# Three stages of a fused eight-layer kernel: an output norm moved into the next batch, state-space norms reordered on whole banks, and a ternary MLP whose products cross the batch boundary

## The edit

Ternary MLP: TensorE's stream is written out by hand; the last two second products of a batch run behind the first and second of the first products of the next one, and on VectorE the input statistics come first, the output is taken after two remainders, and the last remainder comes behind that of x. State space: `place` copies whole PSUM banks (both halves of the heads at once) out of three pairs of banks in turn, the norms stand at other levels, GpSimd's adds to x and its skip products come later, a filler matmul stands before the transposes of the next batch, and TensorE's loop over the batches is written out. Angular attention: the output's normalisation runs in the next batch after its third key_values, and the adds to x come behind that batch's heads.

```diff
@@ -838,13 +837,12 @@
             def body(i, before, more):
-
-                if before:
-                    take_output(i - 1)
+                if more:
+                    a.statistics(eng, i + 1)
                 rest_of_h(i, 0)
                 rest_of_h(i, 1)
-                if more:
-                    a.statistics(eng, i + 1)
+                if before:
+                    take_output(i - 1)
                 rest_of_h(i, 2)
@@ -854,10 +852,11 @@
                     z.normalise(eng, i - 1, source)
-                for f in range(5, FT):
+                for f in range(5, FT - 1):
                     rest_of_h(i, f)
...
                     rest_of_x(i + 1)
+                rest_of_h(i, FT - 1)
 
@@ -941,21 +940,32 @@
 
-            def body(i, more):
+            def body(i, before, more):
                 eng.wait_ge(x_ready, i * EC + EC)
-                for f in range(FT + AHEAD):
-                    if f == FT // 2:
-                        eng.wait_ge(w_ready, 2)
-                    if f < FT:
-                        first_product(i, f)
-                    if f == FT - 2 and more:
-                        a.tensor(eng, i + 1)
-                    if f == AHEAD:
-                        eng.wait_ge(w_ready, 4)
-                        eng.wait_ge(o_taken, i * 2 + 2)
-                    if f >= AHEAD:
-                        mm = second_product(i, f - AHEAD)
-                mm.then_inc(o_psum, 1)
+                first_product(i, 0)
+                if before:
+                    second_product(i - 1, FT - 2)
+                first_product(i, 1)
+                if before:
+                    second_product(i - 1, FT - 1).then_inc(o_psum, 1)
+                first_product(i, 2)
+                first_product(i, 3)
+                eng.wait_ge(o_taken, i * 2 + 2)
+                eng.wait_ge(w_ready, 3)
+                second_product(i, 0)
+                eng.wait_ge(w_ready, 2)
+                first_product(i, 4)
+                second_product(i, 1)
+                first_product(i, 5)
+                if more:
+                    a.tensor(eng, i + 1)
+                second_product(i, 2)
+                first_product(i, 6)
+                eng.wait_ge(act_ready, i * FT + FT - HB)
+                first_product(i, 7)
+                eng.wait_ge(w_ready, 4)
+                for f in range(3, FT - 2):
+                    second_product(i, f)
 
@@ -964,7 +974,12 @@
             eng.wait_ge(w_ready, 1)
-            each_batch(eng, body)
+            body(0, False, True)
+            with eng.Fori(1, NB - 1) as i:
+                body(i, True, True)
+            body(NB - 1, True, False)
+            second_product(NB - 1, FT - 2)
+            second_product(NB - 1, FT - 1).then_inc(o_psum, 1)
 
@@ -1159,6 +1174,7 @@
         Y = [psY, psL[0:2]]
+        level_banks = [psL[0:2], psL[2:4], psY]
         const = s.sem(tag + "const")
@@ -1291,14 +1307,16 @@
 
-            def place(i, L, k):
+            def place(i, L):
                 m = 1 << L
                 mask = w["masks"][:, L * 32:(L + 1) * 32].bitcast(mybir.dt.uint32)
-                mask = mask.rearrange("p (j m) -> p j m", m=m).unsqueeze(1).to_broadcast([P, 8, 32 // m, m])
-                wait_apart(g, eng, l_psum, i * 12 + 2 * L + k + 1)
+                mask = mask.rearrange("p (j m) -> p j m", m=m).unsqueeze(1).to_broadcast([P, 16, 32 // m, m])
+                wait_apart(g, eng, l_psum, i * 12 + 2 * L + 2)
+                if L:
+                    wait_apart(g, eng, placed, i * 12 + 2 * L)
                 for b in range(2):
-                    out = SD[:, b, 2 * k:2 * k + 2, :, :].rearrange("p a q (j e m) -> p (a q) j e m", e=2, m=m)
-                    data = psL[2 * k + b][:, 0:256].rearrange("p (a j m) -> p a j m", a=8, m=m)
+                    out = SD[:, b, :, :, :].rearrange("p a q (j e m) -> p (a q) j e m", e=2, m=m)
+                    data = level_banks[L % 3][b][:, :].rearrange("p (a j m) -> p a j m", a=16, m=m)
                     ve.copy_predicated(out[:, :, :, 1, :], mask, data).then_inc(placed, 1)
@@ -1334,14 +1352,14 @@
                         update(i, L, k)
-                        place(i, L - 1, k)
+                    place(i, L - 1)
                     if before and L == 1:
...
                         z.statistics(eng, i - 1, source, moved, 0)
-                    if before and L == 2:
+                    if more and L == 2:
+                        a.statistics(eng, i + 1)
+                    if before and L == 3:
                         z.normalise(eng, i - 1, source)
-                    if more and L == 3:
-                        a.statistics(eng, i + 1)
                     if more and L == 4:
@@ -1424,17 +1442,14 @@
                         update(i, L, k)
-                    if before and L == 1:
+                    if before and L == 2:
                         z.invert(eng, i - 1)
-                    if before and L == 3:
-                        z.add(eng, i - 1, 0, 2)
                     if more and L == 3:
                         a.gpsimd(eng, i + 1)
-                    if before and L == 4:
-                        z.add(eng, i - 1, 2, TT)
-                    if L >= 5:
-                        weight_skip(i, 2 * (L - 5))
-                        weight_skip(i, 2 * (L - 5) + 1)
+                    if before and L in (4, 5):
+                        z.add(eng, i - 1, 2 * (L - 4), 2 * (L - 3))
+                for p in range(NPAIR):
+                    weight_skip(i, p)
                 if more:
@@ -1592,23 +1607,24 @@
                     eng.wait_ge(b_ready, i * 12 + 2 * (L - 1) + k + 1)
-                    eng.wait_ge(placed, i * 24 + 4 * (L - 1) + 2 * k + 2)
+                if L >= 3:
+                    eng.wait_ge(placed, i * 12 + 2 * (L - 3) + 2)
                 wait_apart(g, eng, c_ready, i * 14 + 2 * L + k + 1)
...
                     for q in range(TT):
-                        at = ((p % 2) * TT + q) * 32
+                        at = (p * TT + q) * 32
                         for b in range(2):
...
                                 late = Ct[r, p, t:t + DS].rearrange("p (j e m) -> p j e m", e=2, m=m)[:, :, 1, :]
-                                mm = te.matmul(psL[2 * k + b][hf * DS:(hf + 1) * DS, at:at + 32], Bt[r, p, t:t + DS],
+                                mm = te.matmul(level_banks[L % 3][b][hf * DS:(hf + 1) * DS, at:at + 32], Bt[r, p, t:t + DS],
                                                late, start=True, stop=True, skip_group_check=True)
...
                 eng.wait_ge(b_ready, i * 12 + 12)
-                eng.wait_ge(placed, i * 24 + 24)
+                eng.wait_ge(placed, i * 12 + 12)
                 for q in range(TT):
@@ -1684,6 +1700,8 @@
                         if more:
+                            eng.wait_ge(placed, i * 12 + 6)
+                            keep_busy(1)
                             turn_rows(i + 1)
@@ -1729,7 +1747,8 @@
                 rows(front(0, C + p), C + p, 1536 + p * P)
-            each_batch(eng, body)
+            for i in range(NB):
+                body(i, i < NB - 1)
 
@@ -2529,9 +2548,14 @@
 
-            def body(i, ahead, more):
+            def source(t):
+                return o[:, t, :]
+
+            def body(i, before, ahead, more):
                 for n in range(1, N):
                     key_values(i, n)
+                    if before and n == 2:
+                        z.normalise(eng, i - 1, source)
                     if n >= 3:
@@ -2541,10 +2565,10 @@
                 if more:
-                    z.vector(eng, i, lambda t: o[:, t, :], o_ready, TT)
+                    z.statistics(eng, i, source, o_ready, TT)
                 else:
                     g.ahead_vector(eng)
-                    g.end_vector(eng, lambda t: o[:, t, :], o_ready, TT)
+                    g.end_vector(eng, source, o_ready, TT)
 
@@ -2555,11 +2579,11 @@
             first_values(0)
-            body(0, True, True)
+            body(0, False, True, True)
             with eng.Fori(1, NB - 2) as i:
-                body(i, True, True)
-            body(NB - 2, False, True)
-            body(NB - 1, False, False)
+                body(i, True, True, True)
+            body(NB - 2, True, False, True)
+            body(NB - 1, True, False, False)
 
@@ -2588,10 +2612,11 @@
                     a.gpsimd(eng, i + 2)
+                if before:
+                    z.add(eng, i - 1, 0, TT)
                 if more:
                     rest_of_rounded(i + 1, 0)
-                if more:
-                    z.gpsimd(eng, i)
+                    z.invert(eng, i)
                 else:
@@ -2599,10 +2624,11 @@
             rest_of_rounded(0, 0)
-            with eng.Fori(0, NB - 2) as i:
-                body(i, True, True)
-            body(NB - 2, False, True)
-            body(NB - 1, False, False)
+            body(0, False, True, True)
+            with eng.Fori(1, NB - 2) as i:
```

(12 more changed lines are left out.)

## The program it belongs to

```python
# ternary MLP (sub-layer 2); _ternary(w) = clip(round(w / mean|w|), -1, 1)
h = gelu(x @ _ternary(W1).T + b1, approximate=False)      # 256 -> 1024
out = h @ _ternary(W2).T + b2                             # 1024 -> 256

# state space (sub-layer 3): 8 heads, state 64, head width 64
dA = exp(A * dt); dB = B_proj * dt
h = dA_t * h + dB_t * x_t                                 # a scan over 512 steps
y_t = einsum('bns,bnsd->bnd', C_t, h)
out = ((y + D * x_heads) * silu(z)) @ W_out.T

# angular attention (sub-layer 7): 16 heads of 64
cos_KV = cumsum(cos_k * V); sin_KV = cumsum(sin_k * V)
heads = (cos_q * cos_KV + sin_q * sin_KV) / (cos_q * cos_K + sin_q * sin_K + EPS)
out = einsum('deh,bthe->btd', W_O, heads)
```

## The kernel as it stood

| | before |
|---|---|
| median of 3 runs | 2411.12 us (2408.37 to 2411.16) |
| the profiled execution | 2415.68 us, span 2414.0 us |
| TensorE busy | 2175.8 us (90%) |
| VectorE busy | 1712.4 us (71%) |
| ScalarE busy | 1057.8 us (44%) |
| GpSimd busy | 963.8 us (40%) |
| mean granted TensorE clock | 0.954 |

### Profiler output for the unedited kernel

The page is one execution under the profiler, slowest core; times in us unless marked ns, Lnnn a source line. Parts: engine busy times, 40 slices in busy tenths (PEclk is TensorE's granted clock), DMA queues, the critical chain, the costliest instruction groups (busy, mean ns, idle before and its releaser), DMA issues. The chain is left out here.

```text
span 2414.0 us, 55160 instructions
## 1 busy us (share of the span) xinstructions
PE 2175.8 (90%) x20916; PEld 1487.9 (62%) x20916; DVE 1712.4 (71%) x3765; ACT 1057.8 (44%) x1655; POOL 963.8 (40%) x849
## 2 busy tenths in 40 slices
PE   7998888899999999988889999979899999989995
PEld 5776777466656665666544544547566666666663
DVE  4666777667887788768868878779655555546887
ACT  3444554444333433325356666655233333333331
POOL 0211223545654564553412223234566555550111
PEclk9998898999999999989989999989999999999998
DMA  4001000000000000000000000010100000000000
GB/s 133 1 0 52 1 0 14 2 2 3 3 2 2 2 2 2 2 3 22 13 1 1 0 0 0 1 40 1 35 1 0 0 0 0 0 1 9 17 17 26
DMA packets 21603, 24.88 MB, mean 10 GB/s; under 512 B 3649, under 2 KB 20033, under 8 KB 21185
## 3 DMA queue, kind: packets, MB, share of 16 engines
q1 hardware_dynamic: 21440, 22.50, 2.9%
HBM read 18.30 MB, written 4.19 MB: 9 GB/s over the span
## 5 line engine op out<-in xcount | busy, mean ns | idle before, releaser
L2038 DVE TENSOR_SCALAR l_wts<-l_psS,l_k_norm 128x384 f32<-128x384 f32 (+3 forms) x512 | 242.9, 544 | 73.9 <-PE l_psS L2308 73.5
L200 POOL TENSOR_TENSOR out_rs<-out_ve,minus_half 128x4 f32<-128x4 f32 x64 | 70.7, 1104 | 476.8 <-DVE out_ve L185 476.7
L1544 PE MATMUL l_psT<-l_xnT,arena 128*128 128x512 f32 x512 | 233.7, 604 | 0.0
L2573 POOL TENSOR_TENSOR l_kv_lo<-l_kv,l_kv_hi 128x1024 fp32r<-128x1024 f32 x64 | 152.1, 2381 | 121.3 <-ACT l_kv_hi L2623 121.3
L125 POOL TENSOR_TENSOR in_rs<-in_ve,minus_half 128x4 f32<-128x4 f32 x64 | 73.6, 1150 | 263.9 <-DVE in_ve L112 263.8
L2197 ACT ACTIVATE l_wts<-l_wts,l_decay 128x1280 f32<-128x1280 f32 x128 | 166.3, 1360 | 6.8 <-DVE l_wts L2038 6.8
L1544 PEld LDWEIGHTS l_psT<-l_xnT,arena 128*128 128x128 f32 x512 | 95.1, 192 | 106.9 <-issue 93.6
L2104 POOL TENSOR_SCALAR_AFFINE_SELECT l_wts<-l_wts 128x512 f32<-128x512 f32 (+1 forms) x93 | 70.6, 789 | 186.7 <-ACT l_wts L2197 186.7
L207 POOL TENSOR_TENSOR x<-x,l_out_y 128x256 f32 (+1 forms) x172 | 129.3, 781 | 29.5 <-DVE l_out_y L191 29.5
L1605 PEld LDWEIGHTS l_psL<-l_Ct,l_Bt 64*64 64x64 f32 x6144 | 102.0, 136 | 55.6 <-issue 51.8
L2623 ACT CAST l_kv_hi<-l_kv 128x1024 fp32r<-128x1024 f32 x64 | 67.0, 1046 | 150.6 <-DVE l_kv L2496 149.9
(11 more groups left out here) (316 smaller groups left out, 5380.0 us busy)
## 6 DMA issues: line engine op xcount, KB each, us to landing
x<-x_dram SPq DMA_DIRECT2D x8, 512.0 KB, 7.2
arena<-l_W_dram SPq DMA_DIRECT2D x4, 1024.0 KB, 9.3
out_dram<-x SPq DMA_DIRECT2D x8, 512.0 KB, 2.9
arena<-l_W_in_dram SPq DMA_DIRECT2D x1, 2056.0 KB, 8.3
arena<-l_W_V_dram SPq DMA_DIRECT2D x1, 1024.0 KB, 5.8
arena<-l_W_O_dram SPq DMA_DIRECT2D x1, 1024.0 KB, 7.7
arena<-l_Wq_dram SPq DMA_DIRECT2D x2, 256.0 KB, 3.5
arena<-l_Wk_dram SPq DMA_DIRECT2D x2, 256.0 KB, 4.0
```

The costliest lines, as they stand in the source:

```text
L1544: mm = te.matmul(ps[:, :], w["W_in"][:, c, cols:cols + P], xnT[:, c, 1:T + 1], start=c == 0, stop=c == EC - 1)
L2038: ins = ve.tensor_scalar(wts[:, f, 4 * par + k, cols(t)], psS[n % RING][:, T_COL[t][0] - first:T_COL[t][0] - first + T_COL[t][1]], k_norm[ ...
L2573: nc.gpsimd.tensor_tensor(kv_lo[t % 3][:, half, :, :], kv[n % 2][:, :, :], kv_hi[t % 3][:, half, :, :].bitcast(F32), ALU.subtract).then_in ...
```

## Expected

TensorE was taken to set the pace where the change acts, its waits being the price to win back. Ternary MLP 25, angular attention 10 and state space 10 us sum to 45: 2411 - 45 = 2366 us, 8 in 10 between 2348 and 2386.

## Timing with the edit

The edit saved 0.79% of the run time.

The kernel now takes 2392.57 us (median of 4 runs, 2390.71 to 2394.47) against 2411.14 us of the kernel before on the same chip: ratio 0.9921, 95% interval 0.9905 to 0.9937. It is faster, by 18.6 us, and lies above the forecast range of 2348 to 2386 us.

The account below looks back on a forecast made before the run.

Parts of the forecast that it names:

- two second products inside the next batch: Ternary MLP, batch end: remainders of h get more time; about 20 us of waits and 11 us of slow matmuls can go.
- about 0.7 us of new waits a batch: Ternary MLP: a new wait for x, as VectorE has nearly TensorE's work in a batch; 31 - 6 = 25 us.
- the normalisation then stands before the first weighing and takes the rest: Angular attention: of the 13.3 us of TensorE's waits for kv, 10 us are won; the moved normalisation takes the rest.
- is not what TensorE waits for most: State space: whole-bank copies relieve VectorE, which TensorE mostly does not wait for; the part's total was 10 us.
- the loop's stall has one size: State space, near batch start: 10.0 us of "issue" waits; 5 counted for writing out the loop, the jump's part left open.
- GpSimd's updates of Bt: State space: they cost 7.3 us; with the adds to x behind the fourth and fifth level, 6 us counted as won.
- the filler: State space: the added filler matmul takes about 1 us back.
- The way to a slower kernel: State space: straight-line code stalls TensorE's stream each half level, 12 x 1.25 us in 7 batches, 105 us; slower: chance 0.04.

## Review

### Why the prediction was wrong

Faster was right, but of the forecast 45 us 18.6 came. The main cause: the whole net gain is that of the ternary MLP, whose stage fell from 180.1 to 161.4 us, and the two other parts, from which 10 us each were expected, gave nothing net, the state space 680.0 to 678.7 us and the angular attention with what follows 700.4 to 701.4 us. By these spans the forecast is short by 6.3 us in the ternary MLP, 8.8 us in the state space and 11.0 us in the angular attention.

**Ternary MLP: mechanism right, one term too small.** The step was that two second products inside the next batch would end the waits for the remainders of h, with the slow matmuls behind them, and that about 0.7 us of new waits a batch would come: 25 us. The waits went, and so did the slow matmuls: the same work is busy 11.4 us less, at a granted clock of 0.97 instead of 0.89. The mis-sized term is the wait that stays: the forecast left about 9 us, 2.9 of the old 22.9 and 6 of new ones, and 16.1 us remained, since a batch now waits up to 1.1 us for the remainder of x and 0.6 us for the output to be taken (10.9 us in all), and the first batch once 5.2 us, where it had waited 3.3. All of them end with VectorE. 18.7 us came.

**Angular attention: the step that failed is "the normalisation then stands before the first weighing and takes the rest".** The forecast counted 10 us net. The wait for kv did go, from 13.3 to 1.1 us. But the normalisation was priced as in its old place, 2.22 us for four, and in the new one it runs beside two GpSimd subtractions of 4.73 us together and takes 5.08 us. TensorE's wait for the first weighing rose from 6.5 to 25.7 us. With those two subtractions cut to a sixteenth, the four normalisations, still in the new place, took 1.38 us, the wait fell to 6.5 us and the kernel to 2365.9 us. The same cut shortened this part of the program by 29.6 us here and by only 10.2 us in the kernel before (one execution). So it is the company, not the place, that took the gain back.

The Trainium skill, page "SBUF — State Buffer", section "Who interferes with whom", says that VectorE's tensor_scalar, which the normalisation is, can run in a mode that needs a port pair shared with GpSimd, and that whichever of the two issues first keeps the pair for its whole instruction while the other is blocked. The trace agrees: in one batch GpSimd's first subtraction starts at 1923.69, ahead of the first normalisation at 1924.13, the longest of the four normalisations takes 2.46 us, about one subtraction (2.35 us), and the four end at 1929.21, just after the second subtraction at 1928.42. That it is a port that the two share is not shown by a row.

**State space: the steps that failed are that VectorE "is not what TensorE waits for most" and that the loop's stall has one size.** The forecast counted 6 us for GpSimd's updates of Bt, 5 for the loop written out and 1 lost to the filler, and nothing for new waits. The old waits went: the 7.3 us for the updates are gone, and waits without a releaser fell from 10.5 to 3.4 us. But 24.7 us of waits came that the kernel before did not have, 16.3 for VectorE's Ct and 8.4 for its copies into SD, and TensorE's idle time in the stage only fell from 51 to 49 us.

The loop's stall was seen, and left open whether the jump back causes it. The runs settle it for six of the eight waits: 6 jumps, 6 stalls, and no wait of that size in the written-out stream; the other two, 2.1 us together, stood behind the loop. But the forecast took the stall as fixed at 1.25 us. It is not: with the new ternary MLP in the program and the state space untouched, the stalls were 2.3 us (14.0 us in 6), the same matmuls were busy 639.1 us instead of 628.8, and the stage grew from 680.0 to 697.5 us. That kernel is 0.36% slower than the kernel before although its ternary stage gains 18.8 us. The full change with the loop put back takes 708.4 us in the stage and 2430.9 us in all. So beside the new ternary MLP the state-space part does bring about 18.8 us (697.5 to 678.7), and nearly all of it makes up for a loss of 17.5 us that the ternary part brought along.

Why the stall grew isn't shown: no run moved the loop by itself, and that its place in the code sets the length, as the sequencer fetches code anew after the jump, is argued. The Trainium skill, page "Runtime: NRT & Kernel Launch", section "Instruction fetch mechanics", says that a taken branch to code outside the fetched window has to wait for that code. The trace agrees as far as it goes: one wait without a releaser behind every jump back, though only 111 matmuls into the iteration in the kernel before and 5 with the longer ternary MLP.

In the written-out stream the new order of the norms, the adds to x and the skip products is worth 16.4 us (the stage took 695.1 us with the old one); the whole-bank copies changed the stage by little more than the scatter (674.6 without, 678.7 with them). These parts were undone one at a time, in the full change, and don't add up to a sum: with the loop put back the stage was 10.9 us longer than the 697.5 us of the old order in the loop.

**The way to a slower kernel** that the forecast named, a stall of the straight-line stream at every half level, did not happen: the largest "issue" wait of the stage left is 0.4 us in 7 batches and 0.8 us once. The loop, not the straight line, was the danger.

### What to carry to other kernels

- Price a moved instruction by what runs beside it in its new place. A VectorE normalisation that takes 0.35 us with GpSimd's subtractions cut short, and 0.55 us beside GpSimd's adds to x, took 1.3 us beside the long subtractions, and that cost this part its whole gain.
- A wait that no engine ends, once behind each jump back of a loop, is a cost of the loop, and it can change when code elsewhere in the program does. Compare the spans of untouched stages too before a gain or loss is put down to the stage that was changed.
- A wait on TensorE that is taken away is worth more than its length where matmuls run slower behind it; size what the next engine, here VectorE, will make it wait for instead.

### What the runs showed of the hardware that was not expected

- TensorE's stall behind a jump back is not the same for the same loop: 1.13 to 1.47 us in the kernel before, after 111 matmuls, and about 2.3 us after 5 matmuls with the same code behind a longer ternary MLP.
- Behind a stall of 2.48 us 123 small matmuls took 3.62 us at a granted clock of 0.50 (the lower level, 1.2 GHz), against 2.14 us for 128 later on at 1.00; behind one of 1.38 us in the kernel before, the clock was 1.00 and the next eight large ones took their usual 3.70 us.
- In the angular attention the input normalisation, whose place among VectorE's work is unchanged, went from 410 to 612 ns on average, as GpSimd's adds to x now fall beside it (in one batch the four run from 1900.67 to 1903.69 us and the adds from 1900.61 to 1903.54); TensorE didn't wait for it.
